# Attention in head halves: sixteen score tiles at once, mask on VectorE, mix and reciprocals in the transposition of the probabilities

### What does this kernel compute?

```python
x = x + einsum('bct,bcd->bdt', x, w0[cond])            # a 32x32 mix of each item
q, k, v = x @ Wq.T, x @ Wk.T, x @ Wv.T                 # 8 query heads in 4 groups, head size 32
q, k = rope(rms(q), pos), rope(rms(k), pos)            # pos = kv_lens + 0..31
k_blocks[blk, :, off] = k;  v_blocks[blk, :, off] = v  # new rows go into the paged cache
k_all, v_all = k_blocks[block_tables], v_blocks[block_tables]
s = einsum('bghtd,bgsd->bghts', q, k_all) / 16         # only keys in (pos - 128, pos] count
x = x + (softmax(masked(s)) @ v_all) @ Wo.T
x = x + einsum('bct,bcd->bdt', x, w2[subject])
x = x + einsum('bct,bcd->bdt', x, w3[subject]) + b3[subject]
```

### Which lines change?

A unit is now one of the two heads of each group for all four items (64 units u in place of 128), and a gather fetches runs of 8 rows for a whole tile. The scores of a unit are 16 matmuls of 32x32 by 176 columns, one for each item and group, into four PSUM banks that are held once. GpSimd builds the mask; VectorE adds it while it takes the maximum, and writes the masked scores to SBUF. The matmul that transposes the probabilities multiplies with the last mix scaled by the reciprocals (made by GpSimd) in place of the identity, in two row halves. VectorE copies 88x1024 elements for each unit from two PSUM banks that are held once. The mask matmuls, the spread of the reciprocals and the separate last mix after the projection go; the last mix of the residual joins the projection's accumulation. The values of a tile are moved by 16 DMAs of 22 partitions by 2 rows, in place of 8 of 44 by 2. Deleted lines are in the listing above.

```diff
-RUN = 4
+RUN = 8
 PARTS = BLOCK // RUN
 WQ = SLOTS * PARTS
-WP = 2 * WQ
+WP = TB * WQ
...
-NU = 4 * NT
-NW = 2 * NT
-RING = 8
-VRING = 4
+NU = GSZ * NT
+CHUNKS = KEYS // WP
+RING = 4
+VRING = 3
+SRING = 3
...
-            def values(W):
-                r, m = W % RING, W % VRING
-                sp.wait_ge(s_win[r], 16 * (W // RING + 1))
-                wait(sp, s_pv, W - VRING + 1)
-                for e in range(2):
-                    for o in range(2):
-                        sp.dma_start(vals[m][WQ * o:WQ * (o + 1), e], win[WQ * e:WQ * (e + 1), r, o:RUN:2, P:2 * P]).then_inc(s_vals[m], 16)
+            def values(n):
+                r, m = n % RING, n % VRING
+                sp.wait_ge(s_win[r], 16 * (n // RING + 1))
+                wait(sp, s_pv, n - VRING + 1)
+                for b in range(TB):
+                    for o in range(WP // WQ):
+                        sp.dma_start(vals[m][WQ * o:WQ * (o + 1), b], win[WQ * b:WQ * (b + 1), r, o:RUN:WP // WQ, P:2 * P]).then_inc(s_vals[m], 16)
...
...
+            def mask(n):
+                wait(pool, s_mk, n)
+                nc.gpsimd.tensor_scalar(dist, kappa, upper[:, n:n + 1], reach[:, n:n + 1], ALU.max, ALU.subtract).then_inc(s_dist, 1)
+                nc.gpsimd.tensor_scalar(near, kappa, lower[:, n:n + 1], None, ALU.min).then_inc(s_dist, 1)
+                wait(pool, s_max, GSZ * (n - 3) + GSZ)
+                pool.wait_ge(s_dist, 2 * n + 2)
+                nc.gpsimd.tensor_tensor(masks[n % 3], near, dist, ALU.subtract).then_inc(s_mk, 1)
+
+            def scaled_mix(u):
+                pool.wait_ge(s_rl, u + 1)
+                wait(pool, s_pt, u - 1)
+                nc.gpsimd.tensor_tensor(mixr[u % 2], mix[:, u // GSZ].rearrange("p e t -> p (e t)").unsqueeze(1).broadcast_to([P, G, 2 * T]),
+                                        rinv[u % 2].unsqueeze(2).broadcast_to([P, G, 2 * T]), ALU.mult).then_inc(s_mr, 1)
+
+            def whole_mix(n):
+                wait(pool, s_wo, n - 1)
+                nc.gpsimd.tensor_tensor(wbd2[n % 2].rearrange("p (r k) -> p r k", r=2),
+                                        mix[:, n].rearrange("p e t -> p (e t)").unsqueeze(1).broadcast_to([P, 2, 2 * T]),
+                                        const("bm2").unsqueeze(2).broadcast_to([P, 2, 2 * T]), ALU.mult).then_inc(s_w23, 1)
...
+            for n in range(3):
+                mask(n)
+            pool.wait_ge(s_mix[1], 16 * TB)
+            whole_mix(0)
+            for j in range(-2, NU):
+                n = (j + 7) // 2
+                if j % 2 == 1 and RING <= n < NT:
+                    new_rows(n)
+                n = (j + 10) // 2
+                if j % 2 == 0 and RING <= n < NT:
+                    old_rows(n)
+                n = (j + 7) // 2
+                if j % 2 == 1 and 3 <= n < NT:
+                    mask(n)
+                if 0 <= j + 2 < NU:
+                    scaled_mix(j + 2)
+                n = (j + 1) // 2
+                if j % 2 == 1 and 1 <= n < NT:
+                    whole_mix(n)
...
+            def masked_scores(u):
+                dve.wait_ge(s_s, u + 1)
+                dve.wait_ge(s_mk, u // GSZ + 1)
+                wait(dve, s_pt, u - SRING + 1)
+                for g in range(G):
+                    ins = v.tensor_tensor_reduce(prob[u % SRING][:, g], ps[g][:, 0:KEYS], masks[u // GSZ % 3], -1.0, MASKED * 256,
+                                                 ALU.add, ALU.min, accum_out=nmax[u % SRING][:, g:g + 1])
                 ins.then_inc(s_max, 1)
 
             dve.wait_ge(s_qtc, NT)
+            for j in range(-3, NU + 4):
+                n = (j - 3) // 2
+                if j % 2 == 1 and 0 <= n < NT:
+                    dve.wait_ge(s_pv, n + 1)
+                    wait(dve, s_wo, n - 1)
+                    v.tensor_copy(ot[n % 2].rearrange("p h b t -> p b h t"), pso.rearrange("p (b h t) -> p b h t", b=TB, h=GSZ)).then_inc(s_ot, 1)
+                u = j + 1
+                if 0 <= u < NU:
+                    dve.wait_ge(s_e, u + 1)
+                    wait(dve, s_mr, u - 1)
+                    v.reciprocal(rinv[u % 2], rsum[u % 2]).then_inc(s_rl, 1)
+                if 0 <= j < NU:
                     dve.wait_ge(s_pt, j + 1)
+                    wait(dve, s_pv, j // GSZ - 1)
+                    v.tensor_copy(pts[0:WP, j % 4].rearrange("p r q e t -> p r (q e t)"), pspt[0:WP]).then_inc(s_pc, 1)
+                if 0 <= j + 3 < NU:
+                    masked_scores(j + 3)
...
+            def keys(w):
+                n, c = w // CHUNKS, w % CHUNKS
+                act.wait_ge(s_kt, w + 1)
+                wait(act, s_s, GSZ * (n - 2) + GSZ)
+                half = RUN // CHUNKS
+                a.copy(kt[n % 2][:, half * c:half * (c + 1)].rearrange("p o k -> p (o k)"), psm[:, 0:half * WP]).then_inc(s_kc, 1)
+
+            def exponent(u):
+                act.wait_ge(s_max, u + 1)
+                wait(act, s_rl, u - 1)
+                for g in range(G):
+                    e = a.activation(prob[u % SRING][:, g], prob[u % SRING][:, g], ACT.Exp, bias=nmax[u % SRING][:, g:g + 1], scale=-1.0,
+                                     accum_out=rsum[u % 2][:, g:g + 1])
                 e.then_inc(s_e, 1)
 
             act.wait_ge(s_kr, NT)
+            a.activation(small[:, 6:7], iota(1), ACT.Exp)
+            for j in range(-4, NU + 4):
+                n = (j - 4) // 2
+                if j % 2 == 0 and 0 <= n < NT:
+                    act.wait_ge(s_wo, n + 1)
                     wait(act, s_out[n % 2], 16 * (n // 2))
+                    a.activation(x4[n % 2], psw, ACT.Identity, bias=biast[:, n:n + 1]).then_inc(s_x4, 1)
+                if 0 <= j + 4 < CHUNKS * NT:
+                    keys(j + 4)
+                if 0 <= j + 2 < NU:
+                    exponent(j + 2)
...
+            def keys(w):
+                n, c = w // CHUNKS, w % CHUNKS
+                pe.wait_ge(s_win[n % RING], 16 * (n // RING + 1))
+                wait(pe, s_kc, w)
+                for o in range(RUN // CHUNKS):
+                    last = nc.tensor.transpose(psm[:, WP * o:WP * (o + 1)], win[0:WP, n % RING, RUN // CHUNKS * c + o, 0:P], ident[0:WP, 0:WP])
                 last.then_inc(s_kt, 1)
 
+            def scores(u):
+                n, h = u // GSZ, u % GSZ
+                pe.wait_ge(s_kc, CHUNKS * (n + 1))
+                wait(pe, s_max, u)
+                for b in range(TB):
+                    for g in range(G):
+                        r = slice(HD * g, HD * (g + 1))
+                        last = mm(ps[g][T * b:T * (b + 1), 0:KEYS], qt[r, n, b, h], kt[n % 2][r, :, WQ * b:WQ * (b + 1)], start=True, stop=True)
                 last.then_inc(s_s, 1)
 
+            def probs(u):
+                pe.wait_ge(s_mr, u + 1)
+                wait(pe, s_pc, u)
+                for g in range(G):
+                    for c in range(CHUNKS):
+                        for r in range(2):
+                            first = 2 * T * (CHUNKS * g + c)
+                            rows = slice(2 * T * r, 2 * T * (r + 1))
+                            last = mm(pspt[0:WP, r, first:first + 2 * T], prob[u % SRING][rows, g, WP * c:WP * (c + 1)],
+                                      mixr[u % 2][rows, g], start=True, stop=True)
                 last.then_inc(s_pt, 1)
 
+            def values(n):
+                pe.wait_ge(s_pc, GSZ * (n + 1))
+                pe.wait_ge(s_vals[n % VRING], 16 * WP // WQ * TB * (n // VRING + 1))
+                wait(pe, s_x4, n)
+                first = GSZ * (n % 2)
+                for b in range(TB):
+                    for c in range(CHUNKS):
                         for g in range(G):
+                            last = mm(pso[HD * g:HD * (g + 1), 2 * T * b:2 * T * (b + 1)], vals[n % VRING][0:WP, b, c, HD * g:HD * (g + 1)],
+                                      pts[0:WP, first:first + GSZ, b // 2, CHUNKS * g + c, b % 2], start=(c == 0), stop=(c == 1))
                 last.then_inc(s_pv, 1)
 
+            def project(n):
+                pe.wait_ge(s_w23, n + 1)
+                pe.wait_ge(s_ot, n + 1)
+                mm(psw, wbd2[n % 2], xall[:, n, :], start=True, stop=False)
+                for h in range(GSZ):
+                    last = mm(psw, ot[n % 2][:, h].rearrange("p b t -> p (b t)"), wo_sb[:, h, :], start=False, stop=(h == GSZ - 1))
+                last.then_inc(s_wo, 1)
+
+            for j in range(-4, NU + 4):
+                if 0 <= j + 2 < NU:
                     scores(j + 2)
+                n = (j - 4) // 2
+                if j % 2 == 0 and 0 <= n < NT:
+                    project(n)
+                if 0 <= j + 4 < CHUNKS * NT:
+                    keys(j + 4)
+                n = (j - 3) // 2
+                if j % 2 == 1 and 0 <= n < NT:
+                    values(n)
+                if 0 <= j < NU:
                     probs(j)
```

More of the change, by code:

```diff
@@ L38 @@
 QKV = QK + G * HD
-NU = 4 * NT
-NW = 2 * NT
-RING = 8
-VRING = 4
+NU = GSZ * NT
```

(205 more changed lines are left out.)

90 lines of the change are left out of this document (22 added, 68 removed).

### What did one profiled run look like?

The page is one execution under the profiler, slowest core; times in us unless marked ns, Lnnn a source line. Parts: engine busy times, 40 slices in busy tenths (PEclk is TensorE's granted clock), DMA queues, the critical chain, the costliest instruction groups (busy, mean ns, idle before and its releaser), DMA issues. The chain is left out here.

```text
span 459.9 us, 13826 instructions
## 1 busy us (share of the span) xinstructions
PE 413.0 (90%) x4874; PEld 271.7 (59%) x4874; DVE 301.0 (65%) x858; ACT 243.4 (53%) x912; POOL 208.9 (45%) x240
## 2 busy tenths in 40 slices
PE   0509899999989899999999999999999999989895
PEld 0205456665644566777667776776766676656663
DVE  3790889889992344766757667676676666667553
ACT  1303556665643344756755675675566466645451
POOL 3204445458834544354445544654455544544200
PEclk9999999999989757999999999999999999999999
DMA  7999614302211843554645554565546555555310
GB/s 236 413 331 356 214 34 130 73 35 67 84 60 48 171 111 80 147 120 122 125 127 129 142 149 129 135 146 140 129 117 146 139 133 126 126 135 142 100 51 29
DMA packets 67731, 62.37 MB, mean 136 GB/s; under 512 B 27003, under 2 KB 59819, under 8 KB 67152
## 3 DMA queue, kind: packets, MB, share of 16 engines
q0 software_dynamic: 20608, 31.64, 26.1%
q1 hardware_dynamic: 44272, 26.38, 20.9%
q10 hardware_dynamic: 2784, 3.48, 2.2%
HBM read 58.15 MB, written 15.76 MB: 161 GB/s over the span
## 5 line engine op out<-in xcount | busy, mean ns | idle before, releaser
L597 DVE TENSOR_REDUCE work<-ps 128x1 f32<-128x176 f32 x256 | 75.0, 334 | 81.9 <-PE ps L862 80.7
L348 POOL DMA_INDIRECT win<-fresh,widx x64 | 68.2, 1066 | 120.6 <-DMA win<-cache,widx 105.2
L714 ACT ACTIVATE work<-ps,work 128x176 f32<-128x176 f32 x256 | 102.3, 410 | 4.4 <-DVE work L597 4.4
L618 DVE COPY work<-ps 88x512 f32<-88x512 f32 x128 | 87.4, 683 | 2.7 <-PE ps L871 2.0
L871 PE MATMUL ps<-cst,work 128*88 128x128 f32 x512 | 84.7, 290 | 0.2 <-ACT work L714 0.2
L341 POOL DMA_INDIRECT win<-cache,widx x64 | 67.8, 1059 | 30.6 <-issue 23.8
L706 ACT COPY work<-ps 128x352 f32<-128x352 f32 x64 | 29.0, 452 | 80.4 <-PE ps L846 70.6
L871 PEld LDWEIGHTS ps<-cst,work 128*88 128x88 f32 x512 | 50.8, 126 | 34.3 <-issue 33.0
L862 PE MATMUL ps<-work,qt 32*64 32x176 f32 x1024 | 70.2, 345 | 0.0
L816 PE MATMUL ps<-wqkv_sb,work 128*128 128x512 f32 x128 | 63.5, 620 | 0.0
L714 ACT ACTIVATION_READ_ACCUMULATOR work<-ps,work 128x1 f32 x256 | 53.1, 207 | 0.0
(11 more groups left out here) (137 smaller groups left out, 562.6 us busy)
## 6 DMA issues: line engine op xcount, KB each, us to landing
work<-win SPq DMA_DIRECT2D x256, 44.0 KB
fresh<-win SPq DMA_DIRECT2D x2, 2048.0 KB, 9.4
out<-work SPq DMA_DIRECT2D x32, 128.0 KB
xall<-x SPq DMA_DIRECT2D x2, 1024.0 KB, 14.7
fresh<-work ACTq DMA_DIRECT2D x1, 2048.0 KB, 28.2
xall<-x SPq DMA_DIRECT2D x1, 2048.0 KB, 19.7
d_w<-xmix SPq DMA_DIRECT2D x2, 512.0 KB, 5.4
wc<-d_w SPq DMA_DIRECT2D x2, 512.0 KB, 8.5
```

Of the source, the lines that this page charges most:

```text
L348: pool.indirect_dma_start(out=win[0:WP, r].rearrange("p o e -> p (o e)"), out_offset=None, in_=partv[1], in_offset=bass.IndirectOffsetOnAx ...
L597: ins = v.tensor_reduce(nmax[U % 4][:, u:u + 1], ps[first + u][:, 0:KEYS], AX.X, ALU.max, negate=True)
L618: v.tensor_copy(pts[j % 4][0:WP, :], pspt[j % 2][0:WP, :]).then_inc(s_pc, 1)
L714: e = a.activation(prob[U % 3][:, u].rearrange("p c k -> p (c k)"), ps[2 * (U % 2) + u][:, 0:KEYS], ACT.Exp, bias=nmax[U % 4][:, u:u + 1], ...
```

### How long did it take before?

| | |
|---|---|
| Median of 3 runs | 458.64 us (452.49 to 461.04) |
| The profiled execution, its own time | 461.74 us |
| Its span in the profile | 459.9 us |
| TensorE busy | 413.0 us (90% of the span), mean granted clock 0.962 |
| VectorE busy | 301.0 us (65%) |
| ScalarE busy | 243.4 us (53%) |
| GpSimd busy | 208.9 us (45%) |
| Moved by DMA | 62.37 MB, 67731 packets |

### What happened to the run time?

The edit cost 41.7% of the run time.

The changed kernel takes 645.93 us (median of 4 runs, 644.59 to 646.20) against 459.84 us before (median of 4, one run more than above): a ratio of 1.417 with a 95% interval of 1.401 to 1.434, 186 us slower.

A forecast was written before the change was run, and what follows sets the result against it. The prediction took the SP queue's sixteen value DMA issues and store as the next limit: 7.9 us per tile instead of 9.0, 1.1 us less over 32 tiles, 36 us off, giving 422 us, range 375 to 480.

The forecast's parts named there:

- the price of an issue: SP queue, value DMAs: time by rows with a small fixed part, 0.47 us for half the rows, 7.9 us per tile.
- its sum for the present: SP queue before the change: eight value DMAs at 0.86 us and a 0.34 us store, 7.2 of 9.0 us per tile.
- The other case: SP queue: 0.86 us per issue whatever its rows, 14.1 us per tile, about 620 us; slower had chance 0.26 overall.
- a chance of 0.64 for faster: Whole kernel: chance of being faster by over 2%; 0.1 was for within 2% and 0.26 for slower.
- What TensorE needs: Attention, TensorE: some 6 us per tile left after the removals, so it no longer sets the pace.
- half of the scores: Attention, TensorE: sixteen score tiles at once in place of four save about half of 2.1 us per tile.
- VectorE's share: Attention, VectorE: same copy volume, eight maxima become eight adds with a maximum; about 5.7 us per tile.
- The add with maximum: Attention, VectorE: eight of these replace eight maxima of 335 ns, put at 0.4 us.
- The alternation of copy and transposition: Attention: with scores and transposed probabilities held once, copy and transposition take turns, some 6 us per tile.

### Why was the prediction wrong?

**The main cause.** The change moves the values of a tile by 16 DMAs in place of 8, and one issue holds the SP queue for 823 ns whether it moves 44 partitions or 22. Sixteen and the output store fill 15 us of the queue per tile, where a tile of the attention took 9.2 us in all before. The old kernel with nothing but its 8 value DMAs per tile cut into 16 took 635.9 us against 459.7; the changed kernel with the same bytes in 8 issues (they land in other places, for the same work behind them) took 478.8 us against 645.9. So the count of issues is shown as the cause in both directions.

**The step that failed** was the price of an issue. The forecast saw that the SP queue would be the next limit, and its sum for the present was right (eight issues at 0.86 us and a store, 7.2 of 9.0 us). It then took the issue time to go with the rows, with a small fixed part: 0.47 us for half the rows, 7.9 us per tile, 422 us. Measured: 0.823 us, or 0.9 us from start to start, 15 us per tile. With the rows of each of the sixteen halved once more (22 partitions by 1 row) an issue still took 0.735 us and the kernel 606.4 us. The other case, an issue that costs the same whatever its rows, was in the forecast as the way to the other side, with 14.1 us per tile and about 620 us; that is what happened, 26 us short of the measured time.

The trace of the kernel before spoke for that case, without proving it. Its value DMAs took 822 ns at the shortest and 823 in the median, but all 256 are of one size, so this says nothing of another size. Issues of other kinds on the same queue say more. The output store, with more rows (128) and more bytes (128 KB against 44), took only 0.34 us; an issue time that went by rows would have made the store the dearer one. And at the start of that trace, which the forecast did not use, a load of 1.5 KB and one of 1 MB took nearly the same (its timeline: start and duration in us):
```profile
0.74 0.38 SPq L268 DMA_DIRECT2D smalli<-choices  x1
...
3.10 0.45 SPq L272 DMA_DIRECT2D xall<-x  x1
```
Two others there were held for 10.39 us (32 KB) and 5.59 us (2 MB). So no order by rows or bytes is to be seen. The trace had no issue of another size of the same kind, and a chance of 0.64 for faster was too much for a price that was guessed.

Of such a queue the Trainium skill says (Perfetto Trace Analysis, What "DMA-bound" means) that a solid track of DMA slices on the issuing engine is a bound of its own, in descriptor generation and not in data movement. The trace of the changed kernel agrees that it is not data movement: the SP queue goes from issue to issue between 400 and 415 us, and the DMA engines are 31% busy in the 100 us before. That it is descriptor generation, no run here shows. The same page of the Trainium skill (DMA Optimizations) says that splitting DMAs may let the whole task finish sooner if the DMA engines are generally idle. Here they were busy for 56% of the time, so that condition was not clearly met; split in two, the old kernel lost 176 us.

**What TensorE needs was put too low as well.** The forecast took off the mask matmuls, the spread of the reciprocals and half of the scores and came to some 6 us per tile. With the SP queue out of the way (2 issues per tile, three quarters of the values not moved) TensorE was busy about 7.7 us of a tile of 8.2 us. The scores did fall, from 2.1 to 1.3 us per tile (22.6 us in 18 tiles), not quite by half. But the matmuls that transpose the probabilities have 64 records per tile, with a weight load for each, in place of 16, and they multiply with the mix where there was a plain transposition; they take 3.2 us per tile (57.7 us in 18), against 2.65 us before (84.7 us in 32). The sum had no term for that, as if the transposition cost the same. These two make some 0.8 of the 1.7 us by which TensorE's work was put too low; the rest was not broken down. The whole gain of the rest of the change is thus some 29 us, 430.5 against 459.7, with three quarters of the values not moved and one execution of each.

**What held.** VectorE's share was about right: 5.7 us per tile forecast, 63.72% of 8.2 us is 5.2. The add with maximum has a record of 330 ns and one of 80 ns for reading the accumulator; they overlap, and one add started 0.26 us after the other, where the estimate was 0.4 us. The alternation of copy and transposition was put at 6 us per tile: with two issues per tile the transposition of a unit (half a tile) took some 1.6 us (57.7 us in 36 units) and its copy 1.22 us, which makes 5.6 us per tile, under the tile's 8.2 us.

**What the forecast left out.** The DMAs of a tile stand in a ring with GpSimd's in-order work: value buffer free, moves issued, landed, gather of old rows, scaled mix, product with the probabilities. With eight issues per tile the SP queue itself needed 8 to 9 us with its store, a tile still took 9.7 us, and the kernel 478.8 us. With two issues per tile and the queue mostly free it still took 430.5 us, so 422 us was not reached even there, where TensorE was busy for 93.63 of 100 us. What the ring costs by itself is read off the chain of waits, not tried.

### What carries over to other kernels?

Count the DMA issues per step on each issuing queue, multiply by the duration of one such issue as the trace has it, and compare with the step: a change that halves the size of each DMA and doubles their number should be priced at an unchanged cost per issue until a trace shows otherwise. That all issues of one size take the same time is no sign either way; look in the trace for issues of other sizes on that queue, and where there are none of the same kind, cut one in two and measure before the kernel is built on it. Whether half of the issues on another engine's queue would have kept the 9 us per tile, no run here tried. An engine that the profile doesn't count as busy, as a DMA-issuing queue, can be 80% full (7.2 of 9.0 us in the kernel before) without showing in the table of busy shares.

### What did the runs show of the hardware?

- An issue of a move inside SBUF on the SP queue took 823 ns (median) with 44 partitions by 2 rows of 512 B and with 22 by 2, and 735 ns with 22 by 1; a store of 128 rows of 1 KB to DRAM took 0.34 us before (median of 32) and 0.50 us after (0.95 us at the longest).
- TensorE's clock fell where it had to wait. The same 32 matmuls on the probabilities, in the changed kernel with eight value DMAs per tile show it: first a window with their 32 weight loads at the granted clock 0.50, then one at 1.00. Its clock was 1.00 from 285 to 291 us; TensorE was then busy for only 0.52 of the 3 us from 291 to 294 us. From 294.3 us it worked without a pause, at 0.50 until 306 us and at 1.00 from 307 to 313 us:
```profile
300.30:302.80 2.50, 2.50 (x36) 2.41 (x32) 0.51 (x2) 0.74 (x4) 1.58 (x2) 0.50 0.46 114
...
307.00:308.40 1.40, 1.40 (x33) 1.33 (x32) 0.00 (x0) 1.38 (x7) 0.06 (x1) 1.00 0.47 118
```
The two clocks are 1.2 and 2.4 GHz. In the changed kernel itself TensorE stood idle ahead of those matmuls for 36.5 us in 13 tiles (4.2 us at the longest), and its clock over 300 to 400 us was 0.57. That makes TensorE look busy (77% of the span) in a kernel in which it isn't the limit; the old kernel with sixteen issues, in the same wait for the SP queue, had it at 0.80 and 76% busy from 300 to 400 us and ended some 10 us before the changed one.
